# Weighted sums by diagonal matrices on TensorE, with four smaller moves, in a four-block transformer kernel

### What is the reference?

```python
x = x + moe_a(ln(x))      # A: 8 experts, width 512, top 2, weights sum to 1; plus a gated shared expert
t = t + moe_b(ln(t))      # B: 8 experts, width 768, top 1, result unweighted
x = x + attention(ln(x))  # C: 12 heads of 16, 4 images of 16x16, with bias terms
t = t + moe_d(ln(t))      # D: 8 experts, width 768, top 2, weights = softmax values
# C, the bias terms:
rel_h = jnp.einsum('bhwc,hkc->bhwk', r_q, Rh)
rel_w = jnp.einsum('bhwc,wkc->bhwk', r_q, Rw)
```

### Which lines change?

Five edits. The sums of A (all four groups) and D (groups 1 to 3) are made on TensorE: VectorE first builds 16 diagonal matrices from the weights, TensorE multiplies them with the rows that came back, and VectorE adds the sum from PSUM in one instruction a group. The zero row is stored right after the first gate load. Queries are also copied in column order, so that the second bias product reads 16 adjacent elements at a time as the first does. The first tile's channels are copied before the second tile's first layer. The index of a store is copied before the wait for the tile's result.

```diff
@@ diagonals
+        diagonal = tile_words.rearrange("p (n q) -> p n q", q=P)
+        q_by_column = carve(w1_words, CH, 2, TOKENS)
+        BY_TENSOR = {"A": range(GROUPS), "D": range(1, GROUPS)}
@@ sync: the zero row, before sw1, sw3 and all experts' weights
             load_gate(A, "gate_a")
+            sp.wait_ge(zeros_ready, 1)
+            sp.dma_start(x_rows[0:1, :], zeros[0:1, 0:C]).then_inc(pad_row, 16)
...
             load_gate(D, "gate_d")
-            sp.wait_ge(zeros_ready, 1)
-            sp.dma_start(x_rows[0:1, :], zeros[0:1, 0:C]).then_inc(pad_row, 16)
@@ gpsimd: store(j)
                     pool.wait_ge(s.row_of, 2)
-                    pool.wait_ge(s.y, j + 1)
+                    if j >= DEPTH:
+                        pool.wait_ge(stored[u], moved(s, j - DEPTH))
                     pool.tensor_copy(store_row[u][:, :], back_row_of[:, j:j + 1]).then_inc(store_row_set, 1)
                     pool.wait_ge(store_row_set, row_set)
+                    pool.wait_ge(s.y, j + 1)
@@ scalar, before key_block(0)
+            for i in range(4):
+                n = QKV_ORDER[i]
+                act.wait_ge(c_q, i + 1)
+                act.activation(q_by_column[:, n // 2, HALF * (n % 2):HALF * (n % 2) + HALF].rearrange("p (b x y) -> p b y x", x=SIDE, y=SIDE),
+                               q_banks[i][0:CH, :].rearrange("p (b y x) -> p b y x", x=SIDE, y=SIDE), ACT.Copy).then_inc(c_q_by_column, 1)
@@ tensor
+            def mix(s, g):
+                pe.wait_ge(back[g], 16 * (back_before[s.name] + s.choices))
+                for t in range(g * GROUP, (g + 1) * GROUP):
+                    for k, rows in enumerate((gather1, gather2)):
+                        last = pe.matmul(bank[2 + g][:, (t % GROUP) * C:(t % GROUP + 1) * C], diagonal[:, k * NT + t, :], rows[:, t, :],
+                                         start=(k == 0), stop=(k == 1))
+                last.then_inc(mixed_ps, 1)
+
-            keep_warm(56)
-            front(B, 5)
-            keep_warm(5)
+            keep_warm(48)
+            pe.wait_ge(diagonals, 2 * NT)
+            for g in BY_TENSOR["A"]:
+                mix(A, g)
+            front(B, 3, bank[6])
+            keep_warm(5, bank[5])
...
-                by_place = q_rel[:, 0].rearrange("p h (b y x) -> p h b y x", b=BATCH, x=SIDE)
+                by_place = (q_rel[:, 0], q_by_column)[i].rearrange("p h (b y x) -> p h b y x", b=BATCH, x=SIDE)
-                    src = by_place[:, :, :, at, :] if i == 0 else by_place[:, :, :, :, at]
+                    src = by_place[:, :, :, at, :]
...
+            pe.wait_ge(c_q_by_column, 4)
...
             experts(D)
+            keep_warm(28)
+            pe.wait_ge(diagonals, 4 * NT)
+            for g in BY_TENSOR["D"]:
+                mix(D, g)
@@ vector
-                for u in range(2):
-                    take_layer(s, u, u, True)
+                take_layer(s, 0, 0, True)
...
-                for u in range(2):
-                    take_channels(s, u, u)
+                take_channels(s, 0, 0)
+                take_layer(s, 1, 1, True)
+                take_channels(s, 1, 1)
...
+            def spread_weights(s):
+                for k in range(2):
+                    for t in range(NT):
+                        dve.tensor_scalar(diagonal[:, k * NT + t, :], ident[:, :], weight[k][:, t:t + 1], None, ALU.mult).then_inc(diagonals, 1)
+
             def combine(s, g):
...
+                if by_tensor:
+                    group = slice(ts[0], ts[-1] + 1)
+                    dve.wait_ge(mixed_ps, mixed(s, g))
+                    dve.tensor_tensor(x[:, group, :], x[:, group, :], bank[2 + g][:, 0:GROUP * C].rearrange("p (n c) -> p n c", n=GROUP),
+                                      ALU.add).then_inc(s.combined, 1)
```

More of the change, by code:

```diff
@@ L293, in build, with mixed @@
                 "v_pad", "s_ps", "max", "max_ps", "less", "t_ps", "exp", "o_ps", "o", "sum_ps", "over", "wide", "over_ps", "norm", "out_ps", "added"))
-        c_spilled_late = sem("attn_spilled_late")
+        c_spilled_late, c_q_by_column = sem("attn_spilled_late"), sem("attn_q_by_column")
         c_aug = [sem(f"attn_aug{r}") for r in range(RING)]
-        stored_out = sem("stored_out")
+        stored_out, diagonals, mixed_ps = sem("stored_out"), sem("diagonals"), sem("mixed_ps")
+        BY_TENSOR = {"A": range(GROUPS), "D": range(1, GROUPS)}
+        def mixed(s, g):
+            return (GROUPS if s is D else 0) + g - BY_TENSOR[s.name][0] + 1
         block = ctx.enter_context(nc.Block())
@@ L730, in keep_warm, with front @@
                     pe.matmul(scratch[:, 0:P], ident[:, :], ident[:, :], start=True, stop=True)
-            def front(s, between, alongside=None):
+            def front(s, between, scratch=bank[3], alongside=None):
                 pe.wait_ge(s.gate_in, 16 if s.gate_rows == CH else 32)
@@ L748, in front @@
                         elif t % GROUP == GROUP - 1 and t < NT - 1:
-                            keep_warm(between)
+                            keep_warm(between, scratch)
             def ranks(s):
@@ L883, in beside_front @@
                     shared_product(0, t - NT // 2 + 1)
-            front(A, 0, beside_front)
+            front(A, 0, alongside=beside_front)
             shared_up(1)
@@ L1293, in experts @@
                     step(s.tiles - 3 + u, (s.tiles - 3 + u) % 2, False, 2 - u)
+            def spread_weights(s):
+                for k in range(2):
+                    for t in range(NT):
+                        dve.tensor_scalar(diagonal[:, k * NT + t, :], ident[:, :], weight[k][:, t:t + 1], None, ALU.mult).then_inc(diagonals, 1)
             def combine(s, g):
-                dve.wait_ge(back[g], 16 * (back_before[s.name] + s.choices))
                 ts = range(g * GROUP, (g + 1) * GROUP)
-                if s.choices == 1:
+                by_tensor = s.choices == 2 and g in BY_TENSOR[s.name]
+                if not by_tensor:
+                    dve.wait_ge(back[g], 16 * (back_before[s.name] + s.choices))
+                if by_tensor:
[3 more added lines that the diff above has]
+                                      ALU.add).then_inc(s.combined, 1)
+                elif s.choices == 1:
                     group = slice(ts[0], ts[-1] + 1)
@@ L1339, in _ @@
             weigh(A)
+            spread_weights(A)
             norm(B, lambda g: combine(A, g))
@@ L1438, in _ @@
             weigh(D)
+            spread_weights(D)
             for g in range(GROUPS):
```

### What does the profiler show before the change?

The page is one execution under the profiler, slowest core; times in us unless marked ns, Lnnn a source line. Parts: engine busy times, 40 slices in busy tenths (PEclk is TensorE's granted clock), DMA queues, the critical chain, the costliest instruction groups (busy, mean ns, idle before and its releaser), DMA issues.

```text
span 537.1 us, 18294 instructions
## 1 busy us (share of the span) xinstructions
PE 483.4 (90%) x7560; PEld 409.7 (76%) x7560; DVE 291.2 (54%) x747; ACT 165.8 (31%) x284; POOL 185.1 (34%) x306
## 2 busy tenths in 40 slices
PE   6969998999998799998999999998795999999970
PEld 6535887988987799997685766665695999999960
DVE  5451366676476465652632656553458455656544
ACT  2303043443211144345112243333111343443410
POOL 5413046676312535532530001000205355545430
PEclk9988999999999799998998999998999899999995
DMA  8991057677151101112135399960020111111105
GB/s 257 277 270 29 1 169 219 203 209 206 41 148 56 38 18 47 42 25 78 40 118 167 97 230 237 242 150 0 29 90 16 32 40 40 41 45 43 34 29 177
DMA packets 48005, 56.81 MB, mean 106 GB/s; under 512 B 5293, under 2 KB 39727, under 8 KB 47922
## 3 DMA queue, kind: packets, MB, share of 16 engines
q1 hardware_dynamic: 41700, 44.54, 31.4%
q0 software_dynamic: 4992, 10.23, 6.7%
q10 hardware_dynamic: 1232, 0.89, 0.6%
HBM read 42.66 MB, written 12.98 MB: 104 GB/s over the span
## 4 chain that ended last, share of the span: by engine, by line
PE 68%; DVE 10%; DMA 8%; SPq 6%; issue 4%; POOL 3%; DVEq 0%; ACT 0%; POOLq 0%
PE bank L807 21%; PE bank L822 14%; PE bank L996 5%; DMA gather<-x_rows,fetch_row 4%; PE bank L1019 4%; PE bank L927 3%; SPq L343 2%; PE bank L1034 2%; PE bank L783 2%; PE bank L948 2%; PE bank L902 2%; PE bank L786 2%; PE bank L730 2%; PE bank L1057 2%; POOL y_rows L519 1%
## 5 line engine op out<-in xcount | busy, mean ns | idle before, releaser
L807 PEld LDWEIGHTS bank<-xt,arena 128*64 128x64 f32 (+1 forms) x3712 | 123.9, 141 | 4.4 <-DVE xt L1260 2.8
L807 PE MATMUL bank<-xt,arena 128*64 128x64 f32 (+1 forms) x3712 | 125.3, 224 | 2.2 <-DVE xt L1260 2.2
L622 ACT ACTIVATE hidt<-bank 128x384 f32<-128x384 f32 (+1 forms) x104 | 46.7, 449 | 138.8 <-PE bank L807 134.7
L1255 DVE COPY arena<-w 128x768 f32 (+1 forms) x128 | 64.3, 563 | 14.8 <-issue 8.4
L824 PE MATMUL bank<-arena,hidt 128*64 128x192 f32 x384 | 72.4, 326 | 0.0
L822 PE MATMUL bank<-w,hidt 128*64 x384 | 72.4, 326 | 0.0
L519 POOL DMA_INDIRECT y_rows<-gather,store_row x52 | 61.4, 1181 | 23.4 <-POOL store_row L517 21.7
L730 PE MATMUL bank<-ident 128*128 128x128 f32 x480 | 62.9, 289 | 6.5 <-POOL token_at L479 4.0
L509 POOL DMA_INDIRECT gather<-x_rows,fetch_row x52 | 54.1, 1040 | 39.8 <-POOL fetch_row L506 38.7
L730 PEld LDWEIGHTS bank<-ident 128*128 128x128 f32 x480 | 59.3, 202 | 7.1 <-POOL token_at L479 4.0
L1282 DVE TENSOR_TENSOR gather<-bank,w_bias 64x192 f32<-64x192 f32 x64 | 22.7, 355 | 58.3 <-PE bank L824 57.8
(11 more groups left out here) (180 smaller groups left out, 801.1 us busy)
## 6 DMA issues: line engine op xcount, KB each, us to landing
w<-in_w_b SPq DMA_DIRECT2D x8, 576.0 KB
w<-in_w_d SPq DMA_DIRECT2D x8, 576.0 KB
x_rows<-xn SPq DMA_DIRECT2D x20, 192.0 KB, 2.6
arena<-in_fc SPq DMA_DIRECT2D x8, 384.0 KB
w<-in_w_b SPq DMA_DIRECT2D x8, 384.0 KB
w<-in_w_d SPq DMA_DIRECT2D x8, 384.0 KB
xn<-y_rows SPq DMA_DIRECT2D x12, 192.0 KB, 3.2
q_rows<-w SPq DMA_DIRECT2D x3, 768.0 KB, 4.3
```

Source lines behind the costliest of these rows:

```text
L622: act.activation(hidt[u][:, n * per:(n + 1) * per, :], h_ps[u][n][:, 0:per * P].rearrange("p (k t) -> p k t", t=P), ACT.Gelu).then_inc(s.h ...
L807: last = pe.matmul(h_ps[u][n][g * SEG:(g + 1) * SEG, k * P + half * SEG:k * P + (half + 1) * SEG], s.tile_w[u][half][0:rows, c, f:f + SEG] ...
L1255: dve.tensor_copy(s.tile_w[u][half][0:rows, c, :], s.w_in[0:rows, c, ds(e, 1), :].rearrange("p o f -> p (o f)"))
```

### What were the times without the change?

| what | value |
|---|---|
| median of three runs | 536.48 us |
| profiled execution: time, span | 538.85 us, 537.1 us |
| TensorE busy | 483.4 us (90%) |
| VectorE / ScalarE / GpSimd busy | 291.2 / 165.8 / 185.1 us |
| granted TensorE clock, mean | 0.96 |
| granted clock, 38 to 63 us | 0.88 |
| granted clock, 271 to 277, 277 to 282, 282 to 290 us | 1.00, 0.76, 0.72 |
| granted clock, 520 to 530, 530 to 537 us | 0.77, 0.50 |
| waits of TensorE for gathered rows, 60 to 145 us | 4.6 us in 4 waits, longest 1.6 us |
| sums of D: group 0 from, group 1 from, group 3 until | 527.39, 529.63, 534.30 us |

### What happened to the run time?

New time over old: 0.9839, so faster.

The changed kernel takes 527.79 us (median of 9 runs, 524.56 to 539.05) against 537.1 us before: a ratio of 0.9839 with a 95% interval of 0.9801 to 0.9876. By the ratio that is 1.6%, or about 8.6 us; the forecast was 13.9 us less.

A forecast was written before the change was run, and what follows sets the result against it. TensorE was taken to bound most of the kernel, so its waits and half-clock work counted. The terms 6.5 + 4.2 - 0.3 + 0.3 + 2.3 + 0.9 gave 13.9 us less: 522.8 us, range 516 to 529.

The forecast's parts named there:

- the zero row: Before A's experts: storing the row first removes TensorE's 4.1 us stand and 2.9 us at half clock, say 6.5 us gained.
- The gain in the attention's preparation: Second bias product and key products save 5.8 us; the queries' spill and read-back let about 4.2 through.
- The early copy of the store's index: About 0.4 us off each of four row waits in A and the ends of A, B and D; 2.3 us.
- The weighted sums on TensorE: Sums of A and D: 0.3 us slower in A, with shorter warm-ups counted, and 0.3 us gained in D.
- The danger named beforehand: Mixes of A and D at half clock, 3 us or more each, loads taking back freed time: about 540 us.
- The first tile of D: Start of D's first tile: 0.9 us earlier, since VectorE no longer copies two layers first.
- the likeliest outcome: Whole kernel: faster by over 2%, chance 0.74, against 0.24 within 2% and 0.02 slower.

### Why the time fell by about 9 us and not by 14

The main cause of the gain is the zero row. With its store behind all of A's weights, GpSimd waited for it until 36.4 us, TensorE stood from 33.97 to 38.11 us, and three products behind ran at 1.2 GHz. With the store at the head of the queue neither is there, and A's experts begin at 57.79 us in place of 65.09, 7.3 us earlier. Put back late in the changed kernel, that one store made it 534.67 us against 527.64: 7.0 of the 9 us, or 6.6 by each kernel's ratio to the kernel before. Moved alone in the kernel before, it gave 532.73 us against 539.16. The forecast had 6.5 for it. The store before the change:

```profile
30.75 0.24 SPq L352 DMA_DIRECT2D x_rows<-gather  x1
...
36.56 0.73 POOL L492 TENSOR_TENSOR tile_w<-tile_w,token_tile 128x320 bf16<-128x320 f32 x1 [14.81 <-DMA x_rows<-gather]
```

It was issued at 30.75 us, behind the issues of all the weights, and the few bytes landed 5.68 us later. The Trainium skill, "DMA: Bandwidth & Descriptors", section "Queues, rings and completion order", says that each DMA engine takes the descriptors of one ring in their order. The 5.68 us fit that; the order on the ring itself is not shown.

**The gain in the attention's preparation was read rightly, and its consequence missed.** The step was: of the 5.8 us that the bias product with adjacent reads and the faster key products save, the spill and read-back of the queries let about 4.2 through. From the first query product to the first scores it went from 30.62 to 27.09 us, 3.5 less, with the read-back ending last. The step did not ask what TensorE's new stand there does to what follows. TensorE stood 1.8 us for the read-back, and 0.8 us in the scores as it had before, fell to 1.2 GHz, and needed 10.85 us for a first attention step of 6.40: 4.45 us given back. So the two stretches together took 37.9 us, against 37.0 before. With 13 in place of 4 warm-up products in the gap, the clock stayed at 1.00, the step took 6.41 us and the kernel 524.91 us, 2.7 less by the medians and 1.3 by the ratios to the kernel before; the gain in the trace is clear, that in the time is not. With the queries read by row again the kernel took 526.77 us, no slower than with the copies. So this term, forecast at 4.2, was worth about nothing as the change stands.

The clock does not fall there each time. In five traces with the faster bias product and the short warm-up TensorE stood 1.7 to 2.0 us for the read-back, and the first step took 9.43 to 10.86 us in four and 6.38 in one, with the same instructions in the stretch. In the five traces without that stand it took 6.4 us each time. The Trainium skill, "TensorE: Matmul & The Clock Gate", Part 1, says that the clock has two levels and that where it changes varies from run to run of one kernel; these traces agree with both.

**The early copy of the store's index was sized by the wrong thing.** The step was: copying the index ahead of the wait takes 0.4 us off each wait for rows in A and off the ends of A, B and D, 2.3 in all. The traces show next to nothing of it; no run put the old order back alone. Before, VectorE's last result in D was written at 521.04 us, the index was copied, and the scatter's instruction began at 521.85, 0.81 us later:

```profile
521.17 0.18 POOL L517 COPY store_row<-back_row_of 128x1 int32<-128x1 int32 x1 [0.29 <-DVE gather L1282]
521.85 0.98 POOL L519 DMA_INDIRECT y_rows<-gather,store_row  x1 [0.49 <-POOL store_row L517]
```

In the changed kernel the copy was long done, and the scatter began 0.76 us behind the result (511.75 to 512.51):

```profile
511.55 0.19 POOL L525 COPY store_row<-back_row_of 128x1 int32<-128x1 int32 x1
512.51 0.99 POOL L528 DMA_INDIRECT y_rows<-gather,store_row  x1 [0.77 <-DVE gather L1312]
```

The shortest distance from a result to its scatter is 0.80 us in each of the three traces with the old order and 0.76 in each of the seven with the new one. TensorE's waits for rows in A add to 4.3 to 4.8 us in those three and to 3.0 to 5.6 in those seven. The copy lay almost wholly in some 0.76 us that pass on GpSimd from a wait's end to the start of an indirect transfer. The same 0.75 to 0.80 us stood ahead of all gathers but the first before the change, in the idle time of their rows, and could have been read there.

**The weighted sums on TensorE.** They were forecast at 0.3 us slower in A and 0.3 faster in D; over all ten traces of the kernel and its variants the signs are the reverse. In A the stretch from the last result to B's logits grew from 23.16 to 23.55 us, since 48 warm-up products hold the first mix back; it was 23.08 with the sums on VectorE. By B's first expert product this is made good: 36.8 to 36.9 us from A's last result in six traces with A's sums on TensorE, 37.13 in the one that has them on VectorE, with the warm-ups as before. In D the end took 15.95 us against 16.06 in the traces compared. Over five traces with the sums on TensorE it took 15.95 to 18.97 us, mean 17.0, and over five with them on VectorE 15.9 to 16.1. The danger named beforehand, mixes at 1.2 GHz after a stand, thus occurred in two of five: from a group's first product to VectorE's addition it takes 3.0 us at 1.2 GHz and 1.6 at 2.4. In the time this does not show: with D's sums on VectorE the kernel took 526.79 us, with all of them 526.3, against 527.64, no difference that these runs can tell.

**The first tile of D** was forecast 0.9 us earlier and came 0.94 earlier (18.52 to 17.58 us behind the logits). In all ten traces it is 18.5 to 18.6 us without the edit and 17.3 to 17.6 with it, since the tile's channels no longer wait for two layers. The edit acts in B as well, which the forecast left out: to B's first expert product it took 37.3 to 38.1 us from A's last result without any of the edits there, and 37.13 with all of them but the sums.

**What was not forecast at all** is that stages vary by themselves. In the changed kernel's trace A's experts took 3.9 us more than before, which looked like an early start given back. A second trace of the kernel before had 84.19 us there against 78.85 in the first, and the changed kernel with the row late 83.98, so the longer time needs no early start. D's experts took 105.98 or 104.41 us, by where the clock rose at their start, and the kernel before has both. Against one trace, such differences hide terms of one or two us.

In sum: of the forecast 13.9 us, 2.3 for the index and 4.2 for the preparation came to nothing. The rest, 7.4, with another half for the zero row, is within the interval of the measured gain (6.7 to 10.7 us, by its ratio). The measured time lay inside the stated range, but near its upper edge, and the likeliest outcome, more than 2% faster, was not met: the ratio of 0.9839 is a gain of 1.6%.

### What carries over to other kernels?

A store of a few bytes that something waits for belongs ahead of the long loads of its queue, not behind them; look at what the first long idle time of each engine waits for. A faster product ahead of a transfer moves a wait, and here a wait of 1.8 us on TensorE cost up to 4.45 us more at half clock behind it: fill the new gap with warm-up products, or expect little from the gain. Before a small copy ahead of an indirect transfer is moved, read the idle time in front of a transfer whose operands have long been ready. Take a second trace of each kernel before a difference of a few us in one stage is explained.

### What was not expected of the hardware?

- A float32 matmul of 128 columns whose moving operand takes every 16th element takes 0.435 us (1.74 for four, at a granted clock of 1.00), twice the 0.22 of one that reads 16 adjacent elements at a time; it takes the same 0.435 at clock 0.50, where the groups still came 1.74 us apart. The Trainium skill, "SBUF — State Buffer", section "Door 1: The DMA port swizzle (why `[64,N]` ≈ `[32,N]`)", says that accesses which each go to another line of 16 bytes pay a penalty; the traces agree, with a factor of two at full clock.
- The granted clock fell while TensorE worked without a gap in that product (1.00 at 276 us, 0.50 from 280 us, busy all the time), in all four traces with queries by row. With adjacent reads it stayed at 1.00 in all six. Why it falls there is not shown.
- TensorE pauses of 0.2 to 3.2 us inside a run of matmuls, with nothing to wait for in the profile, occurred in A's experts in eight of ten traces, in most of them at the same two places of the instruction stream (with 5 and 21 instructions of the run left, some 8 us apart). They lie in the stretch in which B's weights are loaded. The traces speak for late fetches of instructions: each of the 17 pauses longer than 0.3 us ended 2.3 to 2.7 us after the start of a packet of 16,384 bytes on the instruction queue (q8 of the profile), and such packets start some 5 to 6 us apart. In the changed kernel's trace the pauses of 0.97 and 2.30 us ended at 120.42 and 128.49 us, and the packets had started at 117.95 and 126.07. What makes a fetch late was not tested.
